# One power for both norms of a group of rows

**Trace summary.** The page is one execution under the profiler, slowest core; times in us unless marked ns, Lnnn a source line. Parts: engine busy times, 40 slices in busy tenths (PEclk is TensorE's granted clock), DMA queues, the critical chain, the costliest instruction groups (busy, mean ns, idle before and its releaser), DMA issues. The chain is left out here.

```text
span 1138.9 us, 25577 instructions
## 1 busy us (share of the span) xinstructions
PE 947.2 (83%) x7172; PEld 733.4 (64%) x7237; DVE 729.7 (64%) x2005; ACT 506.9 (45%) x958; POOL 359.7 (32%) x467
## 2 busy tenths in 40 slices
PE   1589998889889888988798840899999999999930
PEld 0356766666566666666576530688888888888830
DVE  3457776678677677877677643465656565656538
ACT  0155554455445455555455510444444444444425
POOL 4000141342143134313422355144444444434320
PEclk9799998899899899999999965899999999999975
DMA  5655552454344345545644233321111111111139
GB/s 128 186 167 182 148 162 89 127 159 131 124 141 135 115 135 155 152 120 158 200 134 141 83 137 127 133 57 56 56 56 56 56 56 56 56 56 56 37 122 342
DMA packets 105859, 136.30 MB, mean 120 GB/s; under 512 B 15236, under 2 KB 69892, under 8 KB 105412
## 3 DMA queue, kind: packets, MB, share of 16 engines
q1 hardware_dynamic: 96728, 116.88, 34.2%
q0 software_dynamic: 9088, 18.89, 5.0%
HBM read 86.43 MB, written 52.72 MB: 122 GB/s over the span
## 5 line engine op out<-in xcount | busy, mean ns | idle before, releaser
L583 DVE TENSOR_REDUCE negmax<-sc 128x2 f32<-128x512 f32 (+1 forms) x384 | 246.1, 683 | 58.7 <-PE sc L860 55.4
L1298 PE MATMUL ab_ps<-xhl,w_now 128*128 128x512 f32 x936 | 236.1, 401 | 3.2 <-DVE w_now L1257 2.7
L499 ACT ACTIVATE pk<-sc 128x512 f32<-128x512 f32 x384 | 208.9, 598 | 64.9 <-PE sc L860 58.8
L1161 POOL DMA_INDIRECT expert_outputs<-ys,result_now x156 | 149.2, 957 | 247.8 <-DVE ys L1263 210.2
L1298 PEld LDWEIGHTS ab_ps<-xhl,w_now 128*128 128x128 f32 x936 | 171.4, 190 | 37.0 <-DVE w_now L1257 4.0
L1189 ACT ACTIVATE sa<-ab_ps,bias_now 128x512 f32<-128x512 f32 x156 | 107.6, 690 | 191.8 <-PE ab_ps L1298 188.9
L1234 DVE SCALAR_TENSOR_TENSOR hT<-ab_ps,bias_now,sa 128x512 f32<-128x512 f32 x156 | 116.9, 750 | 100.8 <-ACT sa L1189 80.0
L860 PE MATMUL sc<-km,dense 128*128 128x512 f32 x384 | 148.3, 468 | 17.7 <-DMA dense<-roles 17.7
L1319 PEld LDWEIGHTS y_psb<-w,hT 128*128 128x128 f32 x1248 | 145.3, 192 | 4.6 <-issue 1.4
L1319 PE MATMUL y_psb<-w,hT 128*128 x1248 | 145.7, 275 | 1.0 <-DVE hT L1234 1.0
L860 PE MATMUL sc<-qm,dense 128*128 128x512 f32 x384 | 145.9, 462 | 0.0
(11 more groups left out here) (131 smaller groups left out, 1183.3 us busy)
## 6 DMA issues: line engine op xcount, KB each, us to landing
dense<-roles SPq DMA_DIRECT2D x256, 96.0 KB
roles<-hi SPq DMA_DIRECT2D x64, 256.0 KB
km<-roles SPq DMA_DIRECT2D x128, 96.0 KB
qm<-roles SPq DMA_DIRECT2D x128, 96.0 KB
xg<-expert_inputs SPq DMA_DIRECT2D x39, 264.0 KB, 2.8
roles<-lo SPq DMA_DIRECT2D x32, 256.0 KB
yg<-expert_outputs SPq DMA_DIRECT2D x32, 256.0 KB, 4.1
xs<-in_dram SPq DMA_DIRECT2D x8, 512.0 KB, 3.8
```

The costliest lines, as they stand in the source:

```text
L499: nc.scalar.activation(out.rearrange("p g q -> p (g q)"), bank2(u, b), ACT.Exp).then_inc(exp_ready, 1)
L583: reduce(dst, src, AX.X, ALU.max, negate=True).then_inc(max_ready, 1)
L1161: nc.gpsimd.indirect_dma_start(ys_dram, bass.IndirectOffsetOnAxis(result_now[:, 1 - s, t:t + 1], 0), ys[:, 1 - s, t, :], None).then_inc(y_ ...
L1298: last_i = nc.tensor.matmul(ab_ps[c % 2][ab][:, :], w1_now[:, s, wpart, ab, c * P:(c + 1) * P], xhl[:, s, xpart, :], start=m == 0, stop=m ...
```

**Starting point.**

| what | value |
|---|---|
| median of three runs | 1139.09 us (1138.95 to 1150.76) |
| profiled execution, own time | 1140.71 us |
| its span | 1138.9 us |
| mean granted clock of TensorE, share of full speed | 0.927 |
| busy: PE, DVE, ACT, POOL | 947.2, 729.7, 506.9, 359.7 us |
| stretch 375.50 to 411.26 us: PE busy, granted clock | 33.92 us, 0.90 |
| stretch 411.26 to 447.00 us: PE busy, granted clock | 32.38 us, 1.00 |
| wait of VectorE for `scale` in the last group, at 676.5 us | 2.28 us |

**Task.**

```python
# x: 32 x 256 rows of 128 elements, after the attention
x + ffn(_layernorm(x), ...)

def _layernorm(x, axis=-1, eps=1e-05):
    m = mean(x);  v = var(x)
    return (x - m) / sqrt(v + eps)

def ffn(x, ...):
    eps = finfo(float32).eps                      # 2^-23
    xn = x * rsqrt(mean(x * x) + eps) * ln_w      # x is the output of _layernorm
    logits = xn @ Wg + bg                         # top 2 of 8 experts for each row
    ...
```

**Patch.** GpSimd's chain of seven operations for a group, with a wait on its own semaphore between each and the next, becomes one power. The bracket under the power, v (1 + 2^-23) + 2^-23 * 1e-5, is made by VectorE in place of its plain copy of the variance. The six buffers `dev` and the semaphore of the chain go.

```diff
                 def scale_group(i):
-                    links = [0]
-                    def link(instruction):
-                        links[0] += 1
-                        instruction.then_inc(dev_chain, 2)
-                        pool.wait_ge(dev_chain, 6 * (i - 4) + 2 * links[0])
-                    tt = nc.gpsimd.tensor_tensor
-                    half = minus_half.to_broadcast([P, RT])
                     pool.wait_ge(mv_saved, i - 2)
                     wait(pool, xf_ready, i - 4)
                     pool.sem_inc(turn_p, 1)
-                    link(nc.gpsimd.tensor_scalar(dev[0][:, :], var_now[:, :], 1.0, EPS, ALU.mult, ALU.add))
-                    link(tt(dev[1][:, :], dev[0][:, :], half, ALU.pow))
-                    link(tt(dev[2][:, :], dev[1][:, :], dev[1][:, :], ALU.mult))
-                    link(tt(dev[3][:, :], dev[2][:, :], var_now[:, :], ALU.mult))
-                    pool.sem_inc(turn_p, 1)
-                    link(nc.gpsimd.tensor_scalar(dev[4][:, :], dev[3][:, :], 1.0, RMS_EPS, ALU.mult, ALU.add))
-                    link(tt(dev[5][:, :], dev[4][:, :], half, ALU.pow))
-                    assert links[0] == 6
-                    tt(scale[:, :], dev[1][:, :], dev[5][:, :], ALU.mult).then_inc(scale_ready, 2)
+                    nc.gpsimd.tensor_tensor(scale[:, :], var_now[:, :], minus_half.to_broadcast([P, RT]),
+                                            ALU.pow).then_inc(scale_ready, 2)
...
                 def save_statistics(i, even):
...
-                    nc.vector.tensor_copy(var_now[:, start:start + NT], mv1[:, :, 1]).then_inc(mv_saved, 1)
+                    ts_(var_now[:, start:start + NT], mv1[:, :, 1], 1.0 + RMS_EPS, RMS_EPS * EPS, ALU.mult,
+                        ALU.add).then_inc(mv_saved, 1)
```

More of the change, by code:

```diff
@@ L162, in build_program @@
             slot_now = sba("slot_now", [P, 2, RT], u32)
-            dev = [sba(f"dev{i}", [P, RT], fp32) for i in range(6)]
             var_now = sba("var_now", [P, RT], fp32)
@@ L168, in build_program @@
             mv_saved = sem("mv_saved")
-            dev_chain = sem("dev_chain")
             scale_ready = sem("scale_ready")
```

**Predicted.** The prediction took TensorE to set the pace in the pipelined part, stalling once a group. Thirteen groups give 29 to 31 us and the last group 2 us: 1139 less 32 is 1107 us, range 1092 to 1124.

**Effect.** Change in run time: -4.9%.

The changed kernel takes 1086.69 us in the median of four runs (1085.87 to 1087.53); the kernel before, run beside it, took 1138.95 to 1160.44 us, median 1144.92. The ratio after to before is 0.951 (95% interval 0.944 to 0.958), from the runs within 1.5% of the fastest of their kernel. The profiled execution took 1087.53 us, span 1085.7 us, 53.2 us less than the span before.

What follows compares the result with a forecast made beforehand.

Steps and rivals of the forecast that it cites:

- the cause of the stall: Pipelined groups: GpSimd's chain for `scale` delays the scatters, so VectorE waits 3.15 us for the row buffer and TensorE 2.19 us.
- that is what the span can gain: about 2.2 us a group: Pipelined groups: removing TensorE's wait of 2.19 us gains 2.2 to 2.4 us in each of 13, 29 to 31 us.
- the clock as a way to end lower: TensorE's granted clock, 0.90 or 1.00 by stretch, may fall less often once TensorE stands still less; no size given.
- The 1.54 us between the two stretches: TensorE's clock in the groups: each 0.1 of clock lost was priced at 1.54 us of busy time.
- Its rival, in which denser work is granted less: 13 groups: denser TensorE work loses a further 0.3 of clock each, 60 us against 32 gained, 1167 us; slower chance 0.03.
- 2.7 us as the most: Pipelined groups: the first scatter starts 2.7 us earlier, so the gain per group is never over 2.7 us.
- The last group: Behind the 13 groups: VectorE waits 2.28 us for `scale` itself there, which gives 2 us more.
- The experts' part: The experts' part of the kernel was claimed not to change.
- VectorE's bracket in place of a copy: On VectorE: making the bracket instead of a copy was claimed to cost nothing that shows.

**Why the prediction was wrong: the clock that the stall costs was left out of the sum.**

It forecast 1107 us, 1092 to 1124, from 1139; the kernel takes 1086.69. The direction and the cause of the stall were right; the size was not: the profiled span lost 53.2 us, where 32 were forecast.

**The cause held.** The prediction said that GpSimd's seven-operation chain delays the scatters behind it, that VectorE waits for the scatters before it can fill the row buffer again, and that TensorE waits for VectorE. The changed kernel shows this chain undone: VectorE's idle time ahead of the normed rows fell from 3.15 to 0.26 us, and TensorE's of 2.19 us behind it went. With 2.9 us of spare operations put back ahead of the scatters, though `scale` itself was early, VectorE waited 3.30 us again and the kernel took 1139.57 us; with the same operations behind the scatters it took 1092.79 us. So the main cause is the order on GpSimd's queue, some 3 us of arithmetic ahead of the scatters, and in these groups neither the amount of GpSimd's work nor the latency of `scale`.

**The failed step: "that is what the span can gain: about 2.2 us a group".** It counted the stall's length and nothing behind it. In the profiled run before, five groups of the program's loop (ten groups in the middle of the pipelined part) ran at a granted clock of 0.88 to 0.92 and took 40.5 to 42.1 us; four others at 1.00 took 37.1 to 38.0. In the first kind the clock stood at 0.50 for 7 to 10 us, from the last microsecond of TensorE's stall or up to 1.7 us behind it. With the stall gone all nine take 34.5 to 34.7 us at 1.00. The five gained 31.9 us together; at the 2.99 us of the four others they would have gained 15.0. The clock's share is the difference, 17 us of the 53.2 us that the span lost. That number holds for this execution: with the spare operations put back ahead of the scatters TensorE stalled in all ten groups of the loop, and three of them fell. That the stall's idleness was the reason, and not some other, the kernel before with TensorE's wait filled by spare products shows: VectorE waited as before, 3.3 to 3.9 us in nine of the ten groups, but eight of the ten groups so filled stayed at 1.00 and at 37.3 to 38.0 us, where one, with 3.08 us of idle time left, fell to 0.92, and the time fell by 1.6% (0.6 to 2.6%). The lengths of all the waits, counted in the last section, agree. The prediction had a stretch at 0.90 with 33.92 us of busy time before it, beside one at 1.00 with 32.38. It named the clock as a way to end lower and gave it no term in the sum. The 1.54 us between the two stretches are too small a price besides, as they hold 284 and 289 products: cut from one write of the normed rows to the next, with 302 products each, the group at 0.92 has 36.93 us of busy time and the one at 1.00 behind it 33.65. At 1.54 us for every second of the 13 groups the forecast would have been about 1097 us; with the 17 us that the clock took, about 1090. Its rival, in which denser work is granted less, did not come: the trace after has the same work in less time and the higher mean clock, 0.939 against 0.927. The Trainium skill says in "Perfetto Trace Analysis", section Matmul Optimizations, that the matmul engine scales its power with its utilization and that matmuls should run back to back. The traces agree in part: 0.50 behind some of the stalls, not all, and 1.00 in all ten groups of the changed kernel without one.

**The stall itself was also worth more than said.** The prediction took 2.2 to 2.4 us a group, from TensorE's wait in one group (2.19 us, the second shortest of twelve with a mean of 3.0), and set 2.7 us as the most. Between groups at full clock the span gained 2.6 to 3.5 us, mean 2.99. The most was set by how much earlier the first scatter can start, with the scatters otherwise as long as before. Counted from the cast that makes the slots, the first scatter starts 2.34 us earlier (1.06 us behind the cast's start, not 3.40), and yet VectorE's idle time fell by 2.89 us: the rows also landed sooner, no more than 2.72 us behind the last scatter's record (372.35 to 375.07 us) in place of 3.09. Why they did is not shown. The first group, at whose end VectorE waited 5.85 us, gained 4.95. The last three of the 13 gave only 3.4 us together, one of them 0.4: VectorE waits 5.7 us at its end after the change as well, and the DMA engines moved 408 GB/s there from 510 to 515 us, where the lists' filling and a bias are loaded. That these loads hold the scatters up was not tried. Without the clock the 13 groups gave 35.2 us, where 29 to 31 were forecast.

**What else it said.** The last group, where VectorE waited 2.28 us for `scale` itself, was to give 2 us: its idle time fell to 0.26 us, and from the write of normed rows before to this one the span lost 1.6 us (16.12 to 14.56); all the last groups with the slot tables gave 2.2. The experts' part was not to change: 443.6 and 444.7 us. VectorE's bracket in place of a copy was to cost nothing that shows: either takes 0.16 us for half a group. The sum over the span: 37.4 us of stall and tail, 17 us of clock, less 1.2 us elsewhere. Of the 21 us beyond the forecast, 17 are the clock and about 5 the stall.

**What to carry to other kernels.**

Look at what stands ahead of a DMA issue in its engine's order: 3 us of arithmetic on an engine that is busy a third of the time was here worth 5% of the kernel, because VectorE waited for the buffer that the DMA frees, and TensorE for VectorE. Price a stall of TensorE by comparing whole periods, not the stall alone: sort them by granted clock, and if the slower ones sit at a lower clock right behind the stall, add that difference to the sum with the share of periods that show it. What moves off the critical queue need not be made cheaper; moving it behind the DMA issues keeps nearly the whole gain.

**What the runs showed of the hardware.**

- A TensorE stall of 2 to 6 us was followed in some periods, not in all, by 7 to 10 us at half clock, which began within the stall in the longest ones. Of TensorE's waits for the normed rows in the five traces, all eleven of 2.97 us and more had it, four of eighteen of 2.00 to 2.86 us, and none of the nine that filling had cut to under 1 us. In the trace before, stalls of 2.42 and 2.76 us were followed by it and stalls of 2.26 and 2.75 us were not; what decides stayed open. It goes with the spread of the runs: the kernel with stalls ran from 1137.58 to 1168.86 us on one chip, the one without from 1085.87 to 1087.53.
- GpSimd's power of 128x4 f32 took 1.01 us, a product or a multiply-add of that shape 0.20, and a wait of GpSimd for its own last operation about 0.15 us each.
- An indirect scatter occupies GpSimd for 0.96 us, and the next starts 0.30 us later. Before the change the last one's record ended at 412.21 us (411.25 and 0.96), and VectorE, waiting for it, went on only at 415.30; over the ten groups of the loop this took 2.9 to 3.9 us. The Trainium skill, "Perfetto Trace Analysis", section DMA Instruction — SWDGE (GPSIMD), states that such a record ends when the descriptors have been generated and not when the data have moved; the 3.1 us agree with it.
